# A non-local block on one core: another order at the first and last projection, pairs of tiles in the last image, joined buffers in the second pass

## The chip, the cores and the metric

The kernel runs on one core of a Trainium2 chip. The metric is the device time of one execution in microseconds (us), lower is better. A core has TensorE (PE, matrix products into PSUM), VectorE (DVE), ScalarE (ACT), GpSimd (POOL), SyncE (SP, which here only issues DMAs), and 16 DMA engines that all queues share.

## The reference

The input x is 16 images of 256 channels and 64 x 64 points (N = 4096), float32. Cut to what matters:

```python
g_x     = maxpool2(conv1x1(x, g_w, g_b))        # b, n=1024, 128
theta_x = conv1x1(x, theta_w, theta_b)          # b, n=4096, 128
phi_x   = maxpool2(conv1x1(x, phi_w, phi_b))    # b, 128, s=1024
f = einsum('bni,bis->bns', theta_x, phi_x)
f_div_C = softmax(f, axis=1)                    # over the 4096 points
y = einsum('bns,bsi->bni', f_div_C, g_x)
wy = conv1x1(y, W_w, W_b)
wy = batch_norm(wy)       # mean and variance over all 16 images
return wy + x
```

Because the batch norm needs all images, y is kept in DRAM and the output is made in a second pass.

## The kernel before

Every float32 operand of a product is split in a high part (a copy rounded to fp32r) and a low part (the rest), and a product is three matmuls (split_product, lines 451 to 453): high by low, low by high, high by high. High parts of the scores' exponentials are made by ACT (exp_hi, line 667), low parts by DVE for even j (exp_lo, line 941) and by POOL for odd j (line 1197).

An image b has K = 8 column blocks of 512 points (index k) and J = 8 rows of 128 pooled positions (index j); a tile is one (k, j), 128 x 512. `scores` holds [128, 8, 4096] exponentials of one image. For each image PE first runs projections(b): for each k, project (phi and g), theta and the transpose of g. Then main(b, b - 1) runs the scores of image b interleaved with the attention products of image b - 1 (attend), tile by tile. `ring_hi` and `ring_lo` have four slots of one tile, slot(j) = j % 4. After the last image's scores, main(None, B - 1) runs the attention of the last image alone.

Every engine has its own program, in an order written out by hand, and semaphores hold the programs together. What touches the change:

- **Projections, ACT** (lines 736 to 761): for each k the high part of phi (phi_hi, line 747), at k = 0 also the high part of the transposed y (yT_hi, line 711) of the image before, then theta (theta_hi, line 673, for k < 2, else stage_theta, line 682), then one exp of 128 x 2048. At k = 7 eight scaled_g_hi come first. After the loop follow exp_hi of tiles (0, 0) to (0, 3).
- **Projections, DVE** (lines 1005 to 1035): for each k a cast of x (line 883), which waits for x's DMA, phi_low (line 913), pool_phi (897), pool_g (905), copy_gT (918), for k < 2 theta_lo (924). At k = 7 four scaled_g_lo (985); after the loop phi_low, copy_gT, exp_lo(e, 0, 0) (941) and two scaled_g_lo. Then main begins with store_f (934) of score tile (0, 0), without which PE may not write the fifth score tile: there are four PSUM banks for scores.
- **PE**: theta(b, 1) waits for theta_lo(b, 0), as t_ps is one bank. attend(v, 0, 0) waits for gn_lo and the low part of tile (0, 0).
- **The last image**: for k = 0 DVE makes high and low parts (lines 1094 to 1103) in two halves of four tiles, between them softmax_factors; each high part of the second half waits until PE has read its slot. For k > 0 the work is as in main. copy_y(k - 1) (line 703, then a DMA store of 256 KB, line 706) stands at j = 1 of block k; there is one buffer y32, so it waits for the store before (y_out), and PE's transpose_y(k - 1) at s = 4 waits for it.
- **Second pass**: 64 pieces of 1024 columns; each loads y (512 KB) and two halves of x (512 KB each), makes W y, scales it on ACT, adds x on DVE and stores two times 512 KB. For four pieces the buffers are small tensors and a part of scores (spare); for the others they are eight sets in `scores`, piece n having the 512 columns n of six rows j, so that the 1024 columns of a piece lie in two runs of 2048 bytes per partition. FIRST is the order of the first 12 pieces, which are loaded as blocks of the last image come free (line 424); rounds t = 1 to 6 have eight pieces each and LAST has four. A set is loaded again when its stores have landed (line 432).

Of the kernel before, what the change touches and what calls it, by code (L numbers as in the profile page):

```python
# [21 lines left out]
def nonlocal_block_kernel(nc, x, wT, biases, g_bias_rows, WT, chan, ident_in, out, y_dram):  # L22
# [29 lines left out]
    with ctx:  # L52
# [83 lines left out]

        f_ps = ps("f_ps", [P, 4, NB])
# [91 lines left out]

        def wait_p_lo(eng, v, k, j):  # L230

            if j in POOL_J:
                wait(eng, p_lo_pool, blk(v, k) * NPOOL + (POOL_J.index(j) + 1))
            else:
                wait(eng, p_lo_dve, blk(v, k) * NDVE + (j - sum(q < j for q in POOL_J) + 1))

        def slot(j):
            return j % 4

# [57 lines left out]
        def exp_tile(k, j):  # L297
            return scores[:, j, k * NB:(k + 1) * NB]

# [44 lines left out]
        def _(sp):  # L344
# [58 lines left out]
            def load2(t, n, part):  # L403

                b, cols = in_dram(t, n)
                if part == 0:
                    sp.dma_start(y2[n], y_dram[b, :, cols].rearrange("p (h n) -> p h n", h=2)).then_inc(y2_in[n], 16)  # L407
                else:
                    sp.dma_start(x2[n][part - 1],  # L409
# [20 lines left out]
            with sp.Fori(1, ROUNDS) as t:  # L430
# [14 lines left out]
        def _(pe):  # L445
# [73 lines left out]
            def attend(v, k, j):  # L519
# [10 lines left out]
                s = slot(j)  # L530
                split_product(y_bank(v, k), [(gn_hi[:, j, :], gn_lo[:, j, :], ring_hi[:, s, :], ring_lo[:, s, :])],
# [113 lines left out]
        def _(act):  # L645
# [9 lines left out]
            def exp_hi(v, k, j):  # L655
# [3 lines left out]
                if k == 0 and j < 4:  # L659

                    if not (isinstance(v, int) and v == B - 1):
                        wait(act, theta_mm, blk(v + 1, K - 1 if slot(j) < 2 else K))
                    else:
                        wait(act, y_mm, tile(v, 0, j) - 3)
# [10 lines left out]
            def stage_theta(b, k):  # L675
# [6 lines left out]
                nc.scalar.activation(th32[:, k % 2, :], t_ps, ACT.Identity, bias=bias[:, 0:1]).then_inc(th_staged, 1)  # L682

# [52 lines left out]
            def projections(b, e=None, v=None):  # L736
# [5 lines left out]
                for k in range(K):  # L742
                    if e is not None and k == K - 1:
                        for j in range(J):
                            scaled_g_hi(e, 0, j)
                    wait(act, phi_pooled, blk(b, k) + 1)
# [4 lines left out]
                    if k < 2:  # L751
                        theta_hi(b, k)
                    else:
# [3 lines left out]
                if e is not None:  # L757
                    exp_hi(e, 0, 0)
                    exp_hi(e, 0, 1)
# [59 lines left out]
            def y2_hi(t, n):  # L819
# [3 lines left out]
                nc.scalar.activation(ring_hi[:, s:s + 2, :], y2[n], ACT.Identity).then_inc(y2_hi_made, 1)  # L823
# [11 lines left out]
            def store(t, n):  # L835
                act.wait_ge(x_added, before(t, n) * CH + CH)
                b, cols = in_dram(t, n)
                for c in range(CH):
                    act.dma_start(out_v[b, :, c, cols].rearrange("p (h n) -> p h n", h=2),
                                  x2[n][c]).then_inc(out_done[n], 16)  # L840
# [18 lines left out]
            with act.Fori(1, ROUNDS) as t:  # L859
# [386 lines left out]
```

## Time and profile before

| | |
|---|---|
| median of 3 runs | 2574.47 us (2572.56 to 2575.34) |
| the profiled execution | 2575.16 us, its span 2573.4 us |
| busy share of the span | PE 91%, DVE 76%, ACT 68%, POOL 45% |
| granted TensorE clock, mean | 0.966 of full speed |
| HBM traffic | 193.60 MB read, 125.83 MB written |

The span is the time from the first to the last instruction. It has three stages: one period of 133 us for each image, up to about 2090 us; the attention of the last image, up to about 2176 us; and the second pass. Busy time of PE counts pipelined matmuls with ends that are modelled, so idle gaps of PE are read from starts and from the list of waits. "[0.99 <-DVE th_lo L924]" behind a row says that the engine stood idle for 0.99 us before it and what ended that.

### The profile page before, as it was taken

The page shows a single profiled execution, that of the slowest core. Times are in us where ns is not written, and L with a number is a line of the kernel's source. Part 1 is how long each engine was busy: PE and PEld are TensorE (multiplying, and loading weights), DVE is VectorE, ACT ScalarE, POOL GpSimd, SP SyncE. Part 2 cuts the span into 40 slices and gives each one's busy share as a digit, 9 for nine tenths or more (in the row PEclk, how much of TensorE's full clock was granted, in tenths as well). Part 3 has the DMA queues.
Part 4 walks back from the last instruction along what each step waited for, and adds up shares of the span by engine and source line. Part 5 has one row for each costly group of instructions (what it writes and reads, how often), then busy time and mean ns, then how long its engine had stood idle before and what let it go on. Part 6 is the DMA issues. An engine that isn't in the chain of part 4 may idle for free.

```text
span 2573.4 us, 40219 instructions
## 1 busy us (share of the span) xinstructions
PE 2353.7 (91%) x10378; PEld 1878.5 (73%) x10378; DVE 1956.3 (76%) x4069; ACT 1739.6 (68%) x2737; POOL 1154.8 (45%) x836
## 2 busy tenths in 40 slices
PE   8999999999999999999999999999999978666565
PEld 7777787878787878787878787878788756544444
DVE  6886878787888887787878787878796966755555
ACT  2767676868686868676767676776767686655554
POOL 3455555555555555555555554555554535000000
PEclk9999999999999999999999999999999989987787
DMA  4212122221212121303031303131312127999999
GB/s 133 94 51 78 66 79 70 68 71 64 84 51 94 44 98 44 104 29 114 33 110 37 110 33 106 41 106 37 104 44 82 50 82 257 329 403 400 400 405 379
DMA packets 168920, 320.64 MB, mean 125 GB/s; under 512 B 13280, under 2 KB 13920, under 8 KB 168800
## 3 DMA queue, kind: packets, MB, share of 16 engines
q1 hardware_dynamic: 115808, 218.80, 24.8%
q10 hardware_dynamic: 52992, 100.68, 10.3%
q14 instruction: 98, 0.80, 0.1%
q8 instruction: 22, 0.36, 0.1%
HBM read 193.60 MB, written 125.83 MB: 124 GB/s over the span
## 4 chain that ended last, share of the span: by engine, by line
POOL 35%; issue 33%; SPq 10%; PE 10%; DVE 2%; DMA 2%; ACT 2%; POOLq 1%; ACTq 0%; DVEq 0%
POOL ring_lo L1197 23%; SPq L409 7%; POOL ring_lo L1179 6%; SPq L407 4%; POOL th_lo L1186 3%; POOL gn_lo L1179 2%; PE ty_ps L451 2%; PE f_ps L451 1%; PE ty_ps L453 1%; PE ty_ps L452 1%; PE f_ps L452 1%; PE f_ps L453 1%; DVE scores L1158 1%; DMA scores<-y_dram 1%; DMA y_dram<-y 1%
## 5 line engine op out<-in xcount | busy, mean ns | idle before, releaser
L1197 POOL TENSOR_TENSOR ring_lo<-scores,ring_hi 128x512 fp32r<-128x512 f32 x512 | 728.3, 1426 | 650.1 <-ACT ring_hi L667 632.8
L667 ACT ACTIVATE ring_hi<-scores 128x512 fp32r<-128x512 f32 x1016 | 604.3, 625 | 241.0 <-PE ty_ps L453 225.9
L934 DVE TENSOR_SCALAR_CACHE_REDUCE scores<-f_ps 128x512 f32<-128x512 f32 x1024 | 676.1, 683 | 92.8 <-PE f_ps L453 81.8
L941 DVE TENSOR_TENSOR ring_lo<-scores,ring_hi 128x512 fp32r<-128x512 f32 x512 | 507.7, 992 | 116.7 <-ACT ring_hi L667 115.0
L652 ACT ACTIVATE scores<-scores,neg_max 128x2048 f32<-128x2048 f32 x256 | 511.7, 2000 | 20.2 <-DVE neg_max L948 11.5
L451 PE MATMUL ty_ps<-ring_hi,gn_lo 128*128 128x512 f32 x1024 | 421.5, 412 | 30.3 <-DVE gn_lo L985 14.0
L451 PE MATMUL f_ps<-th_hi,phi_lo 128*128 128x512 f32 x1024 | 407.9, 398 | 13.3 <-DVE scores L934 13.3
L453 PE MATMUL ty_ps<-ring_hi,gn_hi 128*128 128x512 f32 x1024 | 402.2, 393 | 0.0
L452 PE MATMUL ty_ps<-ring_lo,gn_hi 128*128 128x512 f32 x1024 | 402.1, 393 | 0.0
L452 PE MATMUL f_ps<-th_lo,phi_hi 128*128 128x512 f32 x1024 | 400.8, 391 | 0.0
L453 PE MATMUL f_ps<-th_hi,phi_hi 128*128 128x512 f32 x1024 | 400.0, 391 | 0.0
L1179 POOL TENSOR_TENSOR ring_lo<-x_raw,ring_hi 128x512 fp32r<-128x512 f32 x160 | 223.1, 1410 | 139.1 <-DVE ring_hi L883 139.1
L451 PEld LDWEIGHTS ty_ps<-ring_hi,gn_lo 128*128 128x128 f32 x1024 | 193.4, 189 | 99.4 <-DVE ring_lo L941 31.1
L451 PEld LDWEIGHTS f_ps<-th_hi,phi_lo 128*128 128x128 f32 x1024 | 192.7, 188 | 65.8 <-DVE scores L934 22.4
L453 PEld LDWEIGHTS ty_ps<-ring_hi,gn_hi 128*128 128x128 f32 x1024 | 193.5, 189 | 42.7
L453 PEld LDWEIGHTS f_ps<-th_hi,phi_hi 128*128 128x128 f32 x1024 | 192.8, 188 | 42.8
L452 PEld LDWEIGHTS f_ps<-th_lo,phi_hi 128*128 128x128 f32 x1024 | 193.3, 189 | 35.3
L452 PEld LDWEIGHTS ty_ps<-ring_lo,gn_hi 128*128 128x128 f32 x1024 | 194.1, 190 | 32.1
L1186 POOL TENSOR_TENSOR th_lo<-th,th_hi 128x512 fp32r<-128x512 f32 x96 | 125.2, 1304 | 184.4 <-ACT th_hi L688 184.4
L451 PE MATMUL f_ps<-ring_hi,W_lo 128*128 128x512 f32 x128 | 74.7, 583 | 110.5 <-DVE ring_lo L1070 110.5
L1070 DVE TENSOR_TENSOR ring_lo<-scores,ring_hi 128x1024 fp32r<-128x1024 f32 x62 | 75.8, 1223 | 122.9 <-ACT ring_hi L823 122.9
L451 PE MATMUL f_ps<-ring_hi,w_lo 128*128 128x512 f32 x384 | 157.0, 409 | 9.3 <-DVE ring_lo L886 8.5
(134 smaller groups left out, 3757.7 us busy)
## 6 DMA issues: line engine op xcount, KB each, us to landing
scores<-x_dram SPq DMA_DIRECT2D x126, 512.0 KB, 15.6
out_dram<-scores ACTq DMA_DIRECT2D x126, 512.0 KB, 8.1
x_raw<-x_dram SPq DMA_DIRECT2D x97, 512.0 KB, 3.6
y_dram<-y ACTq DMA_DIRECT2D x128, 256.0 KB, 2.0
scores<-y_dram SPq DMA_DIRECT2D x62, 512.0 KB, 15.9
y_dram<-th SPq DMA_DIRECT2D x96, 256.0 KB, 2.1
th<-y_dram SPq DMA_DIRECT2D x96, 256.0 KB, 2.7
x_raw<-x_dram SPq DMA_DIRECT2D x64, 256.0 KB, 3.0
```

Of the source, the lines that this page charges most:

```text
L407: sp.dma_start(y2[n], y_dram[b, :, cols].rearrange("p (h n) -> p h n", h=2)).then_inc(y2_in[n], 16)
L409: sp.dma_start(x2[n][part - 1], x_v[b, :, part - 1, cols].rearrange("p (h n) -> p h n", h=2)).then_inc(x2_in[n], 16)
L451: nc.tensor.matmul(acc, a_lo, m_hi, start=start and i == 0, stop=False)
L452: nc.tensor.matmul(acc, a_hi, m_lo, start=False, stop=False)
L453: last = nc.tensor.matmul(acc, a_hi, m_hi, start=False, stop=stop and i == n - 1)
L652: nc.scalar.activation(cols, cols, ACT.Exp, bias=neg_max[:, h, j:j + 1], accum_out=half_sum[:, h, j:j + 1]).then_inc(exp_done, 1)
L667: nc.scalar.activation(ring_hi[:, slot(j), :], exp_tile(k, j), ACT.Identity).then_inc(p_hi_made, 1)
L934: nc.vector.tensor_scalar(exp_tile(k, j), f_ps[:, j % 4, :], 1.0, None, ALU.mult, ALU.max, accum_out=block_max[:, j, k:k + 1]).then_inc(f_ ...
L941: nc.vector.tensor_tensor(ring_lo[:, slot(j), :], exp_tile(k, j), f32(ring_hi[:, slot(j), :]), ALU.subtract).then_inc(p_lo_dve, 1)
L1179: last = nc.gpsimd.tensor_tensor(lo[:, c, :], x_raw[:, BUF[k], c, :], f32(hi[:, c, :]), ALU.subtract)
L1186: nc.gpsimd.tensor_tensor(lo, th32[:, k % 2, :], f32(hi), ALU.subtract).then_inc(th_lo_pool, 1)
L1197: nc.gpsimd.tensor_tensor(ring_lo[:, slot(j), :], exp_tile(k, j), f32(ring_hi[:, slot(j), :]), ALU.subtract).then_inc(p_lo_pool, 1)
```

## The change

1. **Projections of every image.** ACT makes the high parts of tiles (0, 0) and (0, 1) at k = 7 ahead of phi_hi instead of after the loop, and at k = 0 theta_hi ahead of phi_hi and yT_hi. DVE makes exp_lo(e, 0, 0) at k = 7, ahead of the scaled_g_lo, instead of after the loop.
2. **Last image.** High and low parts are made for two tiles at once (128 x 1024), in three pairs of buffers: ring slots 0 and 1, slots 2 and 3, and phi_hi with phi_lo, which are free by then. All low parts are DVE's; POOL has none.
3. **Second pass.** From round 1 on a piece's 1024 columns are one run of 4096 bytes per partition (whole). Such a buffer covers the old buffers of two neighbours n, n + 1, so round 1's loads wait for the stores of both.

```diff
+        def whole(n, part):
+            j = (CH + 1) * (n % 2) + part
+            return scores[:, j, (n // 2) * QT:(n // 2 + 1) * QT].rearrange("p (h n) -> p h n", h=2)
+
+        def y2_at(t, n):
+            return y2[n] if isinstance(t, int) and t == 0 else whole(n, 0)
...
+        def end_pair(k, j):
+
+            p = (k * J + j) // 2 % 3
+            if p == 2:
+                return tuple(t[:, :].rearrange("p (h n) -> p h n", h=2) for t in (phi_hi, phi_lo))
+            return ring_hi[:, 2 * p:2 * p + 2, :], ring_lo[:, 2 * p:2 * p + 2, :]
+
+        def wait_end_pair_free(eng, k, j):
+
+            eng.wait_ge(f_mm, tile(B, 0, 0))
+            eng.wait_ge(y_mm, tile(B - 1, k, j) - min(4, k * J + j))
...
-                sp.wait_ge(p_lo_pool, (blk(B - 1, n) + 1) * NPOOL)
-                sp.wait_ge(p_lo_dve, (blk(B - 1, n) + 1) * NDVE)
+                sp.wait_ge(p_lo_dve, LAST_LO + (n + 1) * J)
...
-            with sp.Fori(1, ROUNDS) as t:
+            for _, n in round_of(1):
+
+                if n % 2 == 0:
+                    sp.wait_ge(out_done[n], 16 * CH)
+                    sp.wait_ge(out_done[n + 1], 16 * CH)
+                for part in range(CH + 1):
+                    load2(1, n, part)
+            with sp.Fori(2, ROUNDS) as t:
...
+            def end_exp_hi(k, j):
+                wait_end_pair_free(act, k, j)
+                nc.scalar.activation(end_pair(k, j)[0], exp_pair(k, j), ACT.Identity).then_inc(p_hi_made, 2)
...
                     if e is not None and k == K - 1:
                         for j in range(J):
                             scaled_g_hi(e, 0, j)
+                        exp_hi(e, 0, 0)
+                        exp_hi(e, 0, 1)
+                    if k == 0:
+                        theta_hi(b, 0)
                     wait(act, phi_pooled, blk(b, k) + 1)
                     nc.scalar.activation(phi_hi[:, k * P:(k + 1) * P], phi_raw[:, k % 2, :], ACT.Identity,
                                          bias=bias[:, 1:2]).then_inc(phi_hi_made, 1)
                     if k == 0 and v is not None:
                         yT_hi(v, K - 1)
-                    if k < 2:
-                        theta_hi(b, k)
-                    else:
+                    if k == 1:
+                        theta_hi(b, 1)
+                    elif k:
                         stage_theta(b, k)
...
                 if e is not None:
-                    exp_hi(e, 0, 0)
-                    exp_hi(e, 0, 1)
                     exp_hi(e, 0, 2)
                     exp_hi(e, 0, 3)
...
-                            if k2 < K and (k2 > 0 or (j2 >= 4 and not last_image(v))):
+                            if last_image(v):
+                                if j % 2 == 0 and 0 < k2 < K:
+                                    end_exp_hi(k2, j2)
+                            elif k2 < K and (k2 > 0 or j2 >= 4):
                                 exp_hi(v, k2, j2)
...
+            def end_exp_lo(k, j):
+                dve.wait_ge(p_hi_made, tile(B - 1, k, j) + 2)
+                hi, lo = end_pair(k, j)
+                nc.vector.tensor_tensor(lo, exp_pair(k, j), f32(hi), ALU.subtract).then_inc(p_lo_dve, 2)
...
                     if e is not None and k == K - 1:
+                        exp_lo(e, 0, 0)
                         for j in range(4):
                             scaled_g_lo(e, 0, j)
                 phi_low(b, K - 1)
                 copy_gT(b, K - 1)
                 if e is not None:
-                    exp_lo(e, 0, 0)
                     scaled_g_lo(e, 0, 4)
                     scaled_g_lo(e, 0, 5)
...
-                for j in js:
-                    dve.wait_ge(y_mm, tile(B - 1, 0, j) - (3 if part else j))
-                    nc.vector.tensor_copy(ring_hi[:, slot(j), :], exp_tile(0, j)).then_inc(p_hi_made, 1)
-                for j in js:
-                    exp_lo(B - 1, 0, j)
+                for j in js[::2]:
+                    wait_end_pair_free(dve, 0, j)
+                    nc.vector.tensor_copy(end_pair(0, j)[0], exp_pair(0, j)).then_inc(p_hi_made, 2)
+                for j in js[::2]:
+                    end_exp_lo(0, j)
...
-            main(None, B - 1)
```

## Rows read from the trace of the kernel before

**Rows 1.** The page, its head

```profile
span 2573.4 us, 40219 instructions
```

**Rows 2.** By stage: busy of PE, PEld, DVE, ACT, POOL; clock, DMA share, GB/s

```profile
1431.40:1564.30 132.90, 130.31 (x599) 105.47 (x598) 106.59 (x240) 95.46 (x160) 72.22 (x53) 1.00 0.21 71
2112.00:2176.00 64.00, 54.73 (x237) 39.27 (x238) 41.08 (x47) 45.73 (x91) 41.29 (x28) 0.98 0.80 266
2197.00:2250.00 53.00, 36.21 (x136) 26.20 (x135) 39.38 (x34) 36.91 (x36) 0.00 (x0) 0.95 1.02 360
2250.00:2560.00 310.00, 192.31 (x582) 138.10 (x581) 173.10 (x147) 160.94 (x147) 0.00 (x0) 0.79 1.05 402
```

**Rows 3.** List of waits, whole span: engine line waited for: total, times, longest

```profile
PE f_ps L451 <- DVE scores L934: 14.0, 30, 1.1
...
PE ty_ps L451 <- DVE ring_lo L941: 12.6, 16, 0.9
...
PE ty_ps L451 <- DVE th_lo L924: 11.9, 15, 2.6
```

**Rows 4.** First projection of an image in order of time: start, us, instruction

```profile
1429.72 0.20 ACT L734 ACTIVATE corr<-shift_h 128x16 f32<-128x16 f32 x1
...
1430.39 0.68 DVE L905 TENSOR_REDUCE g_raw<-f_ps 128x128 f32<-128x512 f32 x1
...
1431.29 0.68 ACT L673 ACTIVATE th_hi<-ty_ps,bias 128x512 fp32r<-128x512 f32 x1
...
1432.01 0.75 DVE L924 SCALAR_TENSOR_TENSOR th_lo<-ty_ps,bias,th_hi 128x512 fp32r<-128x512 f32 x1 [0.94 <-ACT th_hi L673]
...
1432.81 0.50 PE L451 MATMUL ty_ps<-ring_hi,w_lo 128*128 128x512 f32 x1 [0.99 <-DVE th_lo L924]
```

**Rows 5.** Last projection and first tiles of the same image, the same columns

```profile
1460.85 1.14 DVE L985 SCALAR_TENSOR_TENSOR gn_lo<-gT,factor,gn_hi 128x128 fp32r<-128x128 f32 x4
...
1462.14 3.00 POOL L1197 TENSOR_TENSOR ring_lo<-scores,ring_hi 128x512 fp32r<-128x512 f32 x2 [10.37 <-ACT ring_hi L667]
...
1462.42 1.58 DVE L941 TENSOR_TENSOR ring_lo<-scores,ring_hi 128x512 fp32r<-128x512 f32 x1
...
1463.92 1.63 DVE L985 SCALAR_TENSOR_TENSOR gn_lo<-gT,factor,gn_hi 128x128 fp32r<-128x128 f32 x2
...
1465.47 0.68 DVE L934 TENSOR_SCALAR_CACHE_REDUCE scores<-f_ps 128x512 f32<-128x512 f32 x1
```

**Rows 6.** Preparation of the last image: last exp, last low parts

```profile
2106.42 1.99 ACT L652 ACTIVATE scores<-scores,neg_max 128x2048 f32<-128x2048 f32 x1
...
2108.05 2.35 DVE L941 TENSOR_TENSOR ring_lo<-scores,ring_hi 128x512 fp32r<-128x512 f32 x2
```

**Rows 7.** ACT's copies of y, first and last two of eight

```profile
2117.03 0.67 ACT L703 ACTIVATE y<-ty_ps,pivot 128x512 f32<-128x512 f32 x1
...
2166.90 0.69 ACT L703 ACTIVATE y<-ty_ps,pivot 128x512 f32<-128x512 f32 x1 [2.04 <-DMA y_dram<-y]
...
2175.03 0.69 ACT L703 ACTIVATE y<-ty_ps,pivot 128x512 f32<-128x512 f32 x1 [4.26 <-issue]
```

**Rows 8.** Stores of y in the last image's stage, by tile

```profile
DMA to landing us min/median/max: 2.0/6.1/10.5
```

**Rows 9.** The page, groups: a pair of tiles on DVE

```profile
L1070 DVE TENSOR_TENSOR ring_lo<-scores,ring_hi 128x1024 fp32r<-128x1024 f32 x62 | 75.8, 1223 | 122.9 <-ACT ring_hi L823 122.9
```

**Rows 10.** DMA, 2069 to 2078 us: four loads, 4096-byte runs, slices of 0.225 us

```profile
GB/s 0 0 0 73 109 218 328 255 237 237 146 255 237 328 328 310 218 273 237 273 237 346 346 291 492 364 510 364 455 382 437 401 310 200 109 55 0 0 0 0
DMA packets 577, 2.11 MB, mean 234 GB/s; under 512 B 64, under 2 KB 64, under 8 KB 576
```

**Rows 11.** DMA of 2300 to 2500 us, 2048-byte runs

```profile
DMA packets 41534, 80.09 MB, mean 400 GB/s; under 512 B 2434, under 2 KB 2434, under 8 KB 41534
```

**Rows 12.** SP, first loads of round 1, n = 0 and n = 1

```profile
2195.06 0.38 SPq L407 DMA_DIRECT2D scores<-y_dram  x1
...
2208.06 0.37 SPq L407 DMA_DIRECT2D scores<-y_dram  x1
```

More of the change, by code:

```diff
@@ L134, in nonlocal_block_kernel, with x2_at @@
         assert len(spare) == (CH + 1) * NEXTRA
+        def whole(n, part):
[3 more added lines that the diff above has]
+            return y2[n] if isinstance(t, int) and t == 0 else whole(n, 0)
+        def x2_at(t, n, c):
+            return x2[n][c] if isinstance(t, int) and t == 0 else whole(n, 1 + c)
         f_ps = ps("f_ps", [P, 4, NB])
@@ L238, in slot, with probs @@
             return j % 4
+        def end_pair(k, j):
[6 more added lines that the diff above has]
+            eng.wait_ge(y_mm, tile(B - 1, k, j) - min(4, k * J + j))
+        def probs(v, k, j):
+            if last_image(v):
+                hi, lo = end_pair(k, j)
+                return hi[:, j % 2, :], lo[:, j % 2, :]
+            return ring_hi[:, slot(j), :], ring_lo[:, slot(j), :]
         LOADS = K
@@ L298, in exp_tile, with exp_pair @@
             return scores[:, j, k * NB:(k + 1) * NB]
+        def exp_pair(k, j):
+            return scores[:, j:j + 2, k * NB:(k + 1) * NB]
         def first_image(b):
@@ L529, in attend @@
                 wait_p_lo(pe, v, k, j)
-                s = slot(j)
-                split_product(y_bank(v, k), [(gn_hi[:, j, :], gn_lo[:, j, :], ring_hi[:, s, :], ring_lo[:, s, :])],
+                split_product(y_bank(v, k), [(gn_hi[:, j, :], gn_lo[:, j, :], *probs(v, k, j))],
                               j == 0, j == J - 1).then_inc(y_mm, 1)
@@ L659, in exp_hi @@
                 if k == 0 and j < 4:
-                    if not (isinstance(v, int) and v == B - 1):
-                        wait(act, theta_mm, blk(v + 1, K - 1 if slot(j) < 2 else K))
-                    else:
-                        wait(act, y_mm, tile(v, 0, j) - 3)
+                    wait(act, theta_mm, blk(v + 1, K - 1 if slot(j) < 2 else K))
                 else:
@@ L858, in _ @@
             second(None, FIRST, (1, 0))
-            with act.Fori(1, ROUNDS) as t:
+            second((0, NBUF - 1), round_of(1), (2, 0))
+            with act.Fori(2, ROUNDS) as t:
                 second((t - 1, NBUF - 1), round_of(t), (t + 1, 0))
@@ L1041, in main @@
                             k2, j2 = (k, j + 1) if j + 1 < J else (k + 1, 0)
-                            if k2 == k and not (k == 0 and last_image(v)):
+                            if last_image(v):
+                                if j2 % 2 == 0 and 0 < k2 < K:
+                                    end_exp_lo(k2, j2)
+                            elif k2 == k:
                                 exp_lo(v, k2, j2)
@@ L1048, in main @@
                         if v is not None and j == J - 1:
-                            if k < K - 1:
+                            if k < K - 1 and not last_image(v):
                                 exp_lo(v, k + 1, 0)
```

19 lines of the change are left out of this document (11 added, 8 removed).

## The prediction

> **What bounds the kernel now.** I read the span first [rows 1], then the busy times by stage [rows 2]. One image's period of 132.9 us has PE busy for 130.31 us at full granted clock, so up to about 2090 us only PE's idle gaps can be won. The reader is to see next which gaps these are [rows 3]: three waits come about once per image. In order of time they are theta of tile 1 waiting for DVE's th_lo (11.9 us in 15 gaps), attend(v, 0, 0) waiting for DVE's first low part (12.6 us in 16), and scores waiting for store_f (14.0 us in 30). In the stage of the last image, 2112 to 2176 us, PE is busy for 54.73 of 64 us and the other engines for less, so its chains of waits set the pace. From 2250 us on the DMA share is 1.05 at 402 GB/s while PE has 192.31 us of work in 310, DVE 173.10 and ACT 160.94: this stage is DMA. The stretch before it, 2197 to 2250 us, has a share of 1.02 with only 360 GB/s.
>
> **Part 1a, theta first at the first projection.** In [rows 4] the chain is: DVE's reduction, phi_hi, yT_hi, theta_hi on ACT at 1431.29, th_lo on DVE at 1432.01, PE at 1432.81 after 0.99 us idle. ACT is free once the small exp of corr is done at 1429.72 + 0.20 = 1429.92, and theta's product is ready, so theta_hi can end at about 1430.6. DVE then takes th_lo behind g_raw, which ends at 1430.39 + 0.68 = 1431.07. So th_lo starts 0.94 us earlier. phi_hi waits for DVE's phi_raw anyway, and moves by under 0.1 us. The idle per image is 11.9 / 15 = 0.79 us on average, and the first matmul behind a gap takes 0.50 instead of 0.39 us, 0.11 more. Nearly all of that goes, less about 0.1 us where th_lo still ends after PE comes. That is 0.8 us for each of 15 projections: **-12 us**, bounds -14 (all idle and the slow starts) and -6 (half, if x's DMA, behind which DVE's whole order waits, is next).
>
> **Part 1b, exps and low part earlier at the last projection.** This is where I expect no gain. DVE works without a pause from 1460.85 to 1466.15 [rows 5]: four gn_lo, phi_lo, a copy, the low part of tile (0, 0), two gn_lo, and store_f of score tile (0, 0) at 1465.47. The change puts the low part at the head, so attend(v, 0, 0) no longer waits (0.8 us on average, [rows 3]). But it adds and removes nothing, and store_f stays last. PE comes to the fifth score tile sooner and waits there for the same store_f: the wait moves from one row of [rows 3] to another. Two things can shift this sum. The low part took 1.58 us and two gn_lo took 1.63, while four took 1.14 a moment before, and both long ones lie beside POOL's two low parts (3.00 us together). So DVE loses about 0.9 and 1.1 us to POOL here. After the change ACT makes the high part of tile (0, 1) at about 1460.3 instead of 1462.1, and POOL starts then, so DVE meets the same two POOL operations, once at the low part and once between the gn_lo. Third, attend(v, 0, 1) now ends about 1 us sooner, ACT's next high parts too, and POOL's third operation (tile (0, 5)) starts at about 1465.5 instead of 1466.5. DVE's next gn_lo and the low part of tile (0, 2) come at 1466.0 and stand behind it, and PE needs that low part at 1467.1. I get it at 1467.6, a loss of some 0.4 us per image: **+6 us** for 15. Bounds: the best is that both waits go, (12.6 + 14.0 / 2) / 16 = 1.2 us and two slow starts of 0.11 per image, -21 us; the worst of ordinary cases is one whole POOL operation in the path, 1.5 us less the 0.5 already hidden, +15 us. I take +6 as it is nearest to the rows of DVE's unbroken work.
>
> That POOL and DVE stop each other is read from these durations. The Trainium skill, page SBUF — State Buffer, section Who interferes with whom, states that a VectorE instruction with two SBUF inputs and a GpSimd instruction that reads SBUF block each other fully, in the order of their issue. By that rule the trace agrees: 1.58 us is the rest of POOL's first operation and the low part's own time, not a slower low part. It speaks against bringing POOL's work forward.
>
> **Part 2, the last image.** Preparation: DVE's second pair of low parts ends at 2108.05 + 2.35 = 2110.40, although the last exp ends at 2106.42 + 1.99 = 2108.41 [rows 6], and the softmax factors stand behind both. The second half's first pair now has its own buffers, so DVE can finish before the last exp: **-2 us**, bounds 0 and -2. Then eight blocks: copies of y start at 2117.03 first and at 2175.03 last, 58.0 us for seven periods, 8.3 us each [rows 7]. In pairs DVE has per block four operations of 1.22 us [rows 9] and one of 0.7, 5.6 us, ACT about 6, and POOL drops out with its 41.29 us and with the stops that it gives DVE. What is late next is PE: 54.73 of 64 us busy [rows 2], so at most 9.3 us can go. Three pairs of buffers let ACT be two pairs ahead, against four single slots before. The other limit is the store of y: there is one y32, ACT waited 2.04 us for it at 2166.90, the 4.26 us at 2175.03 have no releaser in the trace, and landing takes 6.1 us in the median and up to 10.5 [rows 8], since the loads of the second pass fill the same DMA engines. Copy and issue add about 1.2 us, so this chain allows 7.3 us per block in the median. 8.3 to 7.3 in seven periods gives **-7 us**, bounds 0 and -9. The loads are issued once a block's low parts are made, which comes sooner now; their total is the same.
>
> **Part 3, the second pass.** 52 of the 64 pieces are in joined buffers (6 rounds of 8, and 4). Each moves 5 x 512 KB = 2.62 MB, together 136 MB, at 402 GB/s 339 us. The trace has four loads with runs of 4096 bytes: 2.11 MB in 576 packets of which 64 are tiny, so 512 of 4096 bytes [rows 10]; this shows that joined runs do become single packets. After their start these reach 492, 364, 510, 364, 455, 382, 437 and 401 GB/s in eight slices, mean 426, against 400 to 402 with 2048-byte packets [rows 2, 11]. A factor 402 / 426 on 339 us would be -19 us, the one bound; eight short slices are a weak sample, though, and the burst's own mean is 234 GB/s with its start. The other bound is 0. I take the middle, **-10 us**. SP's and ACT's issues are no limit: they take 0.38 us when the queue is free [rows 12], and ACT's, DVE's and PE's work per piece stays as it is.
>
> The Trainium skill, page DMA: Bandwidth & Descriptors, section iDMA fabric — 4 AXI ports for 8 engines, asymmetric across TPBs, gives 408.7 GB/s for a single load stream with 4 KiB rows. By that figure the joined runs would win, as an estimate, under 6 us and not 10; the eight slices lie above it, their burst's mean far below.
>
> Against that, round 1. Its load for n = 0 was issued at 2195.06 and that for n = 1 at 2208.06 [rows 12]; now both wait for the store of set 1. One piece's loads, 1.57 MB, start some 8 to 13 us later while the DMA engines have only stores, and that capacity is lost as everything behind is DMA: 1.57 MB at 402 GB/s is **+4 us**, bounds 0 (what is left keeps the engines full) and +8 (again at n = 2). The wait stands at the head of SP's queue and holds all loads of round 1, but FIRST has 12 pieces in SBUF, which last through the stretch up to about 2250 us [rows 2].
>
> **The sum** against the profiled execution (2575.16 us, its span 2573.4, so 1.8 lies around the span): 2575.2 - 12 + 6 - 2 - 7 - 10 + 4 = 2554.2. It stood 0.7 above the median 2574.47, which gives 2553.5.
>
> **Rivals.**
> - *Both waits of the last projection go* (1b at -15 to -21 instead of +6). For it: PE waits in both rows. Against: DVE's unbroken work. 2553.5 - 24 = 2530.
> - *The bytes and not the packets are the limit*, or the joined runs still go in 2048-byte pieces: no gain in part 3. For it: a share of 1.05 already. 2563.5. The skill's page would have it near this one.
> - *The store of y keeps the last image's pace*: earlier loads queue ahead of the stores, 8.3 us stay. For it: [rows 7, 8]. 2560.5.
> - *Slower than before*: at each of 15 last projections, POOL's operations brought forward get in ahead of DVE's gn_lo and store_f. One costs 1.5 us. The change turns slower once more than (12 + 2 + 7 + 10 - 4) / 15 = 1.8 us per image are lost; two operations, 3.0 us, make +45 - 27 = +18, or 2592. Against: only POOL's third operation can newly fall there, as the fourth needs PE to have read a slot first.
>
> **How the numbers follow.** The sum as it stands has 0.48, both waits gone 0.12, part 3 at nothing 0.18, the stores' pace 0.14, slower 0.04; 0.04 is left for mixtures that end near no change. The range reaches over the second to the fourth and the bounds of 1a, without most of the first rival and the last: 2532 to 2567. A measurement of this kernel tells some 0.2%, 5 us, from no change. Only the last case and the mixtures are beyond 2569: faster 0.91, within 0.05, slower 0.04.
>
> **What the profile would show.** 1a: the wait of theta for th_lo falls from 11.9 us to under 3. 1b: the wait for L941 is nearly gone and the one for store_f grows to 20 us or more; if it stays at 14, the rival holds. Part 2: copies of y 7.3 us apart, and no POOL after 2090. Part 3: packets fall by some 33,000, and GB/s over the last 300 us is 414 or so. Wrong it would be above all if POOL's place in 1b is other than I put it, as 15 images multiply each 0.1 us by 15.

## The result and the profile after

The changed kernel takes 2550.44 us (median of 4 runs, 2549.83 to 2551.52) beside 2573.98 us before (4 runs): a ratio of 0.9908, interval 0.9893 to 0.9923, or -23.5 us. Its profiled span is 2548.0 us against 2573.4 [rows 1]. The head of its page and its line of packets:

```profile
span 2548.0 us, 40110 instructions
...
DMA packets 135640, 320.64 MB, mean 126 GB/s; under 512 B 13280, under 2 KB 13920, under 8 KB 135520
```

I cut both traces at two places that both have: ACT's copy of y for the last block of image 14, and the Sqrt that ends the last image.

| stretch | before | after | difference |
|---|---|---|---|
| start to that copy (the images) | 2089.3 | 2071.5 | -17.8 |
| copy to Sqrt (last image) | 94.6 | 89.4 | -5.3 |
| Sqrt to end (second pass) | 389.4 | 387.1 | -2.3 |

These are the two profiled executions. The one before was 1.2 us above its median and the one after 0.6 below, so the spans differ by 25.3 us where the medians differ by 23.5.

The stages of [rows 2] after the change, by the windows view (busy of PE, PEld, DVE, ACT, POOL; clock, DMA share, GB/s):

```profile
1418.40:1550.80 132.40, 130.34 (x602) 106.27 (x601) 107.97 (x242) 95.29 (x161) 71.61 (x53) 1.00 0.21 72
2090.00:2153.00 63.00, 54.04 (x238) 41.22 (x239) 41.97 (x53) 43.67 (x67) 0.00 (x0) 0.95 0.82 269
2174.00:2227.00 53.00, 36.87 (x137) 26.64 (x137) 38.98 (x34) 36.25 (x34) 0.00 (x0) 0.94 0.94 342
2227.00:2537.00 310.00, 195.41 (x587) 141.63 (x586) 176.03 (x149) 162.96 (x148) 0.00 (x0) 0.80 1.02 410
```

An image takes some 0.8 us less (133.1 us before and 132.3 after, mean distance of starts from image 3 to image 15), POOL is out of the last image, and the same 310 us of the second pass move 410 GB/s instead of 402, while the 53 us ahead of them move 342 instead of 360. The list of waits for the names of [rows 3]:

```profile
PE ty_ps L494 <- DVE gT L967: 20.6, 13, 1.6
...
PE f_ps L494 <- DVE scores L983: 5.4, 16, 0.7
...
PE ty_ps L494 <- DVE th_lo L973: 0.3, 1, 0.3
```

The wait for th_lo is gone. Of the other two, one has shrunk to 5.4 us, the other has left the list as the cause, and a row that was not there before has 20.6 us in 13 gaps. First projection, as in [rows 4]:

```profile
1416.98 0.68 ACT L712 ACTIVATE th_hi<-ty_ps,bias 128x512 fp32r<-128x512 f32 x1
...
1417.25 0.68 DVE L954 TENSOR_REDUCE g_raw<-f_ps 128x128 f32<-128x512 f32 x1
...
1417.85 0.74 DVE L973 SCALAR_TENSOR_TENSOR th_lo<-ty_ps,bias,th_hi 128x512 fp32r<-128x512 f32 x1
...
1418.82 0.39 PE L494 MATMUL ty_ps<-ring_hi,w_lo 128*128 128x512 f32 x1
```

th_lo starts right behind g_raw, ends at 1418.59, and PE passes without idle time and at 0.39 us. Last projection of the same image, as in [rows 5]:

```profile
1446.64 1.44 DVE L990 TENSOR_TENSOR ring_lo<-scores,ring_hi 128x512 fp32r<-128x512 f32 x1
...
1448.01 2.16 DVE L1039 SCALAR_TENSOR_TENSOR gn_lo<-gT,factor,gn_hi 128x128 fp32r<-128x128 f32 x4
...
1448.14 1.35 POOL L1254 TENSOR_TENSOR ring_lo<-scores,ring_hi 128x512 fp32r<-128x512 f32 x1 [0.61 <-ACT ring_hi L706]
...
1450.35 0.28 DVE L967 TENSOR_TENSOR gT<-ty_ps,g_bias 128x128 f32 x1
...
1450.76 0.49 PE L494 MATMUL ty_ps<-ring_hi,gn_lo 128*128 128x512 f32 x1 [1.60 <-DVE gT L967]
...
1451.07 0.68 DVE L983 TENSOR_SCALAR_CACHE_REDUCE scores<-f_ps 128x512 f32<-128x512 f32 x1
```

The first attention product needs y_ps, which the transposed g shares, so it waits for DVE's copy of gT(7). Before, that copy stood right ahead of the low part, which began at 1462.42:

```profile
1462.22 0.28 DVE L918 TENSOR_TENSOR gT<-ty_ps,g_bias 128x128 f32 x1
```

Now the low part (1.44 us beside POOL's first operation) and four gn_lo (2.16 beside its second, 1.14 before) stand ahead of it. Copies of y in the last image, first and last three, as in [rows 7]:

```profile
2098.03 0.69 ACT L746 ACTIVATE y<-ty_ps,pivot 128x512 f32<-128x512 f32 x1 [1.42 <-PE ty_ps L496]
...
2136.43 0.69 ACT L746 ACTIVATE y<-ty_ps,pivot 128x512 f32<-128x512 f32 x1 [1.27 <-DMA y_dram<-y]
...
2145.20 0.69 ACT L746 ACTIVATE y<-ty_ps,pivot 128x512 f32<-128x512 f32 x1 [2.22 <-DMA y_dram<-y]
...
2151.97 0.69 ACT L746 ACTIVATE y<-ty_ps,pivot 128x512 f32<-128x512 f32 x1 [3.01 <-PE ty_ps L496]
```

They come (2151.97 - 2098.03) / 7 = 7.7 us apart, 8.3 before. The DMA view of 200 us of the second pass in slices of 5 us, first the slices of the kernel before in the stretch of [rows 11], then the changed kernel:

```profile
GB/s 407 355 407 407 387 408 406 408 407 406 409 408 382 408 369 393 407 408 408 407 408 404 381 406 407 341 408 406 408 408 408 407 408 386 407 401 404 407 406 407
...
GB/s 366 415 418 374 412 408 420 420 419 419 388 408 406 364 392 406 419 420 420 419 420 389 420 419 419 419 419 420 419 419 420 410 420 415 415 420 419 420 419 421
DMA packets 22610, 82.32 MB, mean 412 GB/s; under 512 B 2516, under 2 KB 2516, under 8 KB 22610
```

SP's first loads of round 1, n = 0, 1 and 2, as in [rows 12]:

```profile
2180.48 0.34 SPq L444 DMA_DIRECT2D scores<-y_dram  x1
...
2183.36 0.55 SPq L444 DMA_DIRECT2D scores<-y_dram  x1
...
2202.14 0.33 SPq L444 DMA_DIRECT2D scores<-y_dram  x1
```

With nearly half the packets the rate of an undisturbed slice is up by 3%. The price: the first load of round 1 is issued 19.6 us after the Sqrt (2180.48 - 2160.90), before 11.1 us (2195.06 - 2183.97). The load for n = 1 comes no later than before (22.5 us against 24.1), the one for n = 2 does (41.2 against 34.9).

### The profile page after: what moved, and what is told of

The parts are those of the page before. It is cut to its first block, busy times and chain, and to the rows that moved or that the text cites. A ratio compares the mean times of both kernels' runs of the same rounds, so it can differ in the third digit from the quotient of the medians.

```text
span 2548.0 us, 40110 instructions
## 1 busy us (share of the span) xinstructions
PE 2342.7 (92%) x10378; PEld 1882.5 (74%) x10378; DVE 1960.6 (77%) x4065; ACT 1731.7 (68%) x2709; POOL 1096.1 (43%) x804
## 4 chain that ended last, share of the span: by engine, by line
PE 74%; SPq 10%; DVE 7%; issue 3%; DMA 2%; ACT 2%; DVEq 1%; ACTq 1%; POOL 0%
PE f_ps L494 12%; PE f_ps L496 12%; PE f_ps L495 12%; PE ty_ps L494 11%; PE ty_ps L496 11%; PE ty_ps L495 11%; SPq L446 6%; SPq L444 3%; DVE scores L983 2%; PE cov_ps L581 2%; DVE gn_lo L1039 2%; PE cov_ps L591 2%; DVE scores L1215 1%; DMA scores<-y_dram 1%; ACT scores L694 1%
## 5 line engine op out<-in xcount | busy, mean ns | idle before, releaser
L1254 POOL TENSOR_TENSOR ring_lo<-scores,ring_hi 128x512 fp32r<-128x512 f32 x480 | 669.5, 1397 | 622.4 <-ACT ring_hi L706 622.4
L706 ACT ACTIVATE ring_hi<-scores 128x512 fp32r<-128x512 f32 x960 | 571.4, 623 | 244.2 <-PE ty_ps L496 231.8
L990 DVE TENSOR_TENSOR ring_lo<-scores,ring_hi 128x512 fp32r<-128x512 f32 x480 | 474.1, 988 | 94.6 <-ACT ring_hi L706 92.8
L494 PE MATMUL ty_ps<-ring_hi,gn_lo 128*128 128x512 f32 x1004 | 408.4, 407 | 35.2 <-DVE gT L967 20.6
L495 PE MATMUL ty_ps<-ring_lo,gn_hi 128*128 128x512 f32 x1004 | 393.2, 392 | 0.0
L496 PE MATMUL ty_ps<-ring_hi,gn_hi 128*128 128x512 f32 x1004 | 393.0, 391 | 0.0
L746 ACT ACTIVATE y<-ty_ps,pivot 128x512 f32<-128x512 f32 x128 | 87.9, 687 | 106.8 <-PE ty_ps L496 103.3
```

The costliest lines, as they stand in the source:

```text
L494: nc.tensor.matmul(acc, a_lo, m_hi, start=start and i == 0, stop=False)
L495: nc.tensor.matmul(acc, a_hi, m_lo, start=False, stop=False)
L496: last = nc.tensor.matmul(acc, a_hi, m_hi, start=False, stop=stop and i == n - 1)
L706: nc.scalar.activation(ring_hi[:, slot(j), :], exp_tile(k, j), ACT.Identity).then_inc(p_hi_made, 1)
L746: nc.scalar.activation(y32[:, :], y_bank(v, k), ACT.Identity, bias=pivot[:, 1:2], accum_out=y_sum[:, par(v), k:k + 1]).then_inc(y_copied, 1)
L990: nc.vector.tensor_tensor(ring_lo[:, slot(j), :], exp_tile(k, j), f32(ring_hi[:, slot(j), :]), ALU.subtract).then_inc(p_lo_dve, 1)
```

## Experiments

Each was timed beside the kernel before, whose medians there were 2574.6 to 2575.9 us; the ratios are to those. Where a run is compared with the changed kernel, that is with the 2550.44 us above; the kernel before read up to 1.9 us higher in these experiments than there, so such a difference is no surer than that. "Images", "last image" and "second pass" are the stretches of the table above.

**Part 1a alone (kernel before).**

```diff
+                    if k == 0:
+                        theta_hi(b, 0)
                     wait(act, phi_pooled
...
-                    if k < 2:
-                        theta_hi(b, k)
-                    else:
+                    if k == 1:
+                        theta_hi(b, 1)
+                    elif k:
```

> The kernel before with part 1a alone: ScalarE makes theta_hi of tile 0 ahead of phi_hi and yT_hi. Theory (the first-projection chain ScalarE, VectorE, TensorE is shortened and nothing takes its place): the first projection's gap of 0.5 to 1.2 us goes in 15 images and image 2's gap of 2.8 us shrinks, -12 to -14 us; the two gaps of the last projection stay. Rival (x's DMA, behind which VectorE's order waits, is next): -6 us at most. Second rival: the whole -18 us that the images' stage gained comes from here.

2561.21 us, ratio 0.9946 (0.9929 to 0.9962), -13.6 us; the images 12.9 us shorter. Its waits:

```profile
PE f_ps L451 <- DVE scores L936: 13.9, 30, 1.1
PE ty_ps L451 <- DVE ring_lo L943: 12.6, 16, 0.9
PE ty_ps L451 <- DVE th_lo L926: 1.4, 1, 1.4
```

Only the th_lo row falls; the other two are those of [rows 3]. The step does what it says, alone.

**Part 1b alone (kernel before).** exp_hi of tiles (0, 0) and (0, 1) and exp_lo(e, 0, 0) stand ahead of the scaled g:

```diff
+                        exp_lo(e, 0, 0)
                         for j in range(4):
                             scaled_g_lo(e, 0, j)
...
-                    exp_lo(e, 0, 0)
```

> The kernel before with part 1b alone: first high parts and first low part earlier at the last projection. Theory: VectorE's work up to store_f is the same, so images 3 to 15 gain nothing (the gap ahead of the first attention product grows to about 2 us, that ahead of the fifth score tile goes); but in images 1 and 2 the kernel before had GpSimd's third operation fall between VectorE's scaled_g_lo, some 2.5 us each, and that goes: -4 to -6 us. Rival (the prediction's): +6 us, 0.4 per image. Rival: both waits go, -15 us or more.

2574.38 us, ratio 0.9997 (0.9987 to 1.0006): nothing, neither my forecast of +6 nor the -4 to -6 of the theory above.

```profile
PE ty_ps L451 <- DVE gT L918: 20.6, 13, 1.6
PE ty_ps L451 <- DVE th_lo L924: 13.6, 15, 2.4
PE f_ps L451 <- DVE scores L934: 5.4, 16, 0.7
```

The wait for gT is there without the rest of the change, so 1b makes it. In PE's starts of images 3 and later, the time from the first score product to the first attention product grows from 3.89 to 4.72 us (medians), and from there to the second matmul of the 11th score product it falls from 11.11 to 10.3: a wash. Images 1 and 2 gain some 2.3 us each there against the trace of the kernel before. That trace has a fall of the granted clock in each of the two (shown below), and without a fall the same images gain some 0.8 us. The projections of image 2 take 38.79 us, before 37.45. Here the granted clock is 0.50 from 231.5 us on for 3.4 us, and part 2 alone, whose images are those of the kernel before, has the same (232.9 us, 38.66 us). At the start of image 3 the run is 3.0 us ahead (356.59 against 359.62), at the end of the images 1.1 us. From image 3 on it takes 1731.7 us against 1729.7, but three other runs with the old images take 1731.0 to 1731.7, so no price of 1b is seen there.

**Parts 1a and 1b together (kernel before).** Both diffs.

> The kernel before with part 1 alone, both of its edits together (theta's high part first at the first projection, and the first exponentials and the first low part ahead of the scaled g at the last projection), without parts 2 and 3. Apart they gave -13.6 us (theta first) and -0.4 us (low part first). In the changed kernel the images took 17.8 us less than before. Theory (the two edits help each other: the second frees the bad order of images 1 and 2, 4 to 5 us, only if the first projection doesn't give it back): -17 to -19 us against before, time 2555.5 to 2557.5. Rival (the two add up and the rest of the 17.8 us comes from elsewhere in the change): -14 us, time 2560.5.

2558.55 us against 2575.9, ratio 0.9936 (0.992 to 0.9953): -17.4 us by medians, -16.5 by the ratio. That is nearer to the theory, though -14, the rival, lies in the interval. By the traces it is 3.1 us ahead of 1a alone at the start of image 3 (354.58 against 357.64), and it keeps that. One trace of each doesn't decide it, though. The kernel before and the runs of part 2 alone, part 3 alone and the pair wait alone have the same images, and their image 3 starts at 359.62, 359.14, 358.53 and 355.40 us. So 1b together with 1a is worth about 3 us, and that the two help each other is not shown. What 1b removes is seen in the kernel before, image 1 (POOL, DVE, then a window of PE):

```profile
125.26 3.15 POOL L1197 TENSOR_TENSOR ring_lo<-scores,ring_hi 128x512 fp32r<-128x512 f32 x2 [10.24 <-ACT ring_hi L667]
...
125.88 2.68 DVE L985 SCALAR_TENSOR_TENSOR gn_lo<-gT,factor,gn_hi 128x128 fp32r<-128x128 f32 x2
...
129.09 1.28 DVE L985 SCALAR_TENSOR_TENSOR gn_lo<-gT,factor,gn_hi 128x128 fp32r<-128x128 f32 x1
...
131.12 0.47 PE L451 MATMUL ty_ps<-ring_hi,gn_lo 128*128 128x512 f32 x1 [0.88 <-DVE ring_lo L941]
```

```profile
131.80:135.20 3.40, 3.40 (x10) 2.68 (x9) 3.40 (x10) 1.12 (x2) 0.00 (x0) 0.50 0.01 2
```

Two gn_lo take 2.68 us and one takes 1.28, each about a POOL operation long. PE idles twice, and after that the granted clock is 0.50, 1.2 GHz, for 3.4 us. The same comes in image 2 at 268.4 us. The pair-wait run, which has the same images, has the same two gaps of PE in image 1 and no such stretch. The window that stands as far behind the gaps there:

```profile
132.50:135.90 3.40, 3.40 (x17) 2.81 (x16) 3.40 (x10) 1.59 (x3) 0.99 (x1) 1.00 0.01 2
```

From the first score product to that 32nd score matmul, image 1 takes 17.3 us with the fall and 15.7 without, and 14.9 with 1b. Five traces have this order of images 1 and 2, ten such places, and the fall stands at four. Nine traces have the order of 1b or one of the later orders there, and it stands at none of eighteen.

**Part 2 alone (kernel before).** The last image in pairs of tiles with pair buffers, parts 1 and 3 left out; its core:

```diff
+            def end_exp_hi(k, j):
+                wait_end_pair_free(act, k, j)
+                nc.scalar.activation(end_pair(k, j)[0], exp_pair(k, j), ACT.Identity).then_inc(p_hi_made, 2)
```

> The kernel before with part 2 alone: the last image in pairs of tiles, GpSimd out of it. Theory from the changed kernel's trace: -5 us (94.6 to 89.4 us from the last copy of y of image 14 to the root), copies of y some 7.7 us apart. Rival (the prediction's size): -9 us. Rival (stores of y set the pace as before): -2 us.

2570.86 us, ratio 0.9981 (0.9971 to 0.999), -3.9 us by medians and -4.9 by the ratio; the last image 94.64 to 89.60, as in the changed kernel.

**Part 3 alone (kernel before).** Joined buffers, with the pair wait of round 1:

```diff
+        def y2_at(t, n):
+            return y2[n] if isinstance(t, int) and t == 0 else whole(n, 0)
...
+                if n % 2 == 0:
+                    sp.wait_ge(out_done[n], 16 * CH)
+                    sp.wait_ge(out_done[n + 1], 16 * CH)
```

> The kernel before with part 3 alone: joined buffers with 4096-byte runs from round 1 on, with the wait for both stores in round 1. Theory: the plateau of the DMA rate rises from 408 to 420 GB/s, but part is lost at round 1 and at the end: -2 to -3 us in all. Rival (the prediction's size): -6 us. Rival (bytes, not packets, are the limit): +2 to +4 us.

2572.72 us, ratio 0.9992 (0.9982 to 1.0001), -2.1 us, which by itself is not clear of no change; second pass 387.1. The traces agree on a small gain: five with this second pass take 386.9 to 388.6 us for it, five with the old one 388.1 to 391.5, 1.5 us more in the mean. The three parts add up: -17.4 - 3.9 - 2.1 = -23.4, measured -23.5. Each of them is uncertain by 2 to 4 us, so that they meet to 0.1 is luck.

**The pair wait alone, old buffers (kernel before).** Only the last three lines of that diff.

> The kernel before with one thing of part 3 alone: its old buffers and 2048-byte runs, but round 1's loads wait for the stores of two neighbouring sets, as the joined buffers need. Theory: the DMA engines lack loads for some us after the first stores, +3 to +4 us; with part 3 as a whole at -2 us the longer runs by themselves bring some -6 us. Rival: the wait costs nothing, as the stage is bound later on, and the longer runs bring no more than -2 us.

2578.69 us, ratio 1.0016 (1.0007 to 1.0026), +4.1 us; second pass 393.7. Its loads of round 1 for n = 0, 2 and 4 come 9.2, 8.2 and 6.5 us later after the Sqrt than before (20.3, 43.1 and 60.3 us), and 60 us after it 17.1 MB have moved against 18.3. So the longer runs by themselves give 2.1 + 4.1 = 6.2 us, a difference of two runs whose intervals lie apart; the five second passes above are 6.2 us shorter than this one in the mean, too.

**gT first (changed kernel).** To test whether the new wait is worth what it shows:

```diff
-                        for j in range(4):
-                            scaled_g_lo(e, 0, j)
+                        scaled_g_lo(e, 0, 0)
                 phi_low(b, K - 1)
                 copy_gT(b, K - 1)
+                if e is not None:
+                    for j in range(1, 4):
+                        scaled_g_lo(e, 0, j)
```

> The changed kernel with VectorE's last copy of g (and the last phi_lo) moved ahead of three of the four scaled_g_lo. Theory: in the changed kernel the first attention product waits for this copy (1.8 us); now it starts about 1.3 us sooner, but store_f of the first score tile comes at the same time as before and takes the wait over: the gap splits in two again, and 0 to -0.4 us per image, 0 to -6 us, is won. Rival (the copy alone sets it): -1.3 us per image, -19 us.

2545.2 us, ratio 0.9883 (0.9866 to 0.9899), -5.2 us against the changed kernel's 2550.44. Its waits:

```profile
PE ty_ps L494 <- DVE gT L967: 10.3, 13, 0.8
...
PE f_ps L494 <- DVE scores L983: 8.1, 30, 0.7
```

Half of the wait goes (10.3 us) and 2.7 us of it turn up at store_f. By the medians of PE's starts the two segments are 3.93 + 10.78 us against 4.71 + 10.33: -0.33 us per image, -5 for 15.

**store_f first as well.** Of the gn_lo, two stay at the projection and six go behind the store_f of tiles 0 to 4.

> As the kernel before it in this list, and six of the eight scaled_g_lo stand behind store_f of the first score tiles. Theory (VectorE's row of work up to store_f is what the last projection waits for): about four scaled_g_lo of 0.27 us leave that row, so 0.8 to 1.2 us per image, -12 to -18 us against the changed kernel, if GpSimd's operations do not fall into it. Rival (GpSimd's operation takes the place): 0 to -5 us.

2552.01 us, ratio 0.9908 (0.9891 to 0.9924): +1.6 us against the changed kernel, where I had expected -12 or more. The segments are 3.93 + 11.25.

```profile
1454.77 1.45 DVE L1039 SCALAR_TENSOR_TENSOR gn_lo<-gT,factor,gn_hi 128x128 fp32r<-128x128 f32 x1
1454.77 1.29 POOL L1253 TENSOR_TENSOR ring_lo<-scores,ring_hi 128x512 fp32r<-128x512 f32 x1 [2.88 <-ACT ring_hi L706]
...
1458.22 0.77 DVE L1039 SCALAR_TENSOR_TENSOR gn_lo<-gT,factor,gn_hi 128x128 fp32r<-128x128 f32 x1
...
1460.52 0.51 PE L494 MATMUL ty_ps<-ring_hi,gn_lo 128*128 128x512 f32 x1 [0.42 <-DVE ring_lo L990]
```

The store_f of tile (0, 0) comes 1.05 us earlier than in the two kernels before it, as meant, but PE gets nothing from it. One gn_lo beside POOL's third operation takes 1.45 us, as one does in the changed kernel; in the kernel with gT first it takes 0.77. Two more now stand ahead of the low part that PE takes up at 1460.52, one of them 0.77 us long, and PE waits there, where neither of the other two kernels has a wait. Small operations can't be spread at will here; the place decides what they cost.

**Spare sets last in round 0 (changed kernel).**

```diff
-        FIRST = [(0, n) for e in range(NEXTRA) for n in (e, NBUF + e)] + [(0, n) for n in range(NEXTRA, NBUF)]
+        FIRST = [(0, n) for n in range(NBUF + NEXTRA)]
```

> The changed kernel with the second pass's first 12 pieces in another order: the eight in scores first, the four in spare buffers last, so that two neighbouring sets come free one after the other. Theory (round 1's late loads cost DMA time): loads of round 1 start some 5 us sooner and the 53 us stretch with 342 GB/s comes nearer to 400: -3 to -6 us against the changed kernel. Rival (the late start is made up for anyway): within 1 us.

2544.4 us, ratio 0.9881 (0.9865 to 0.9898), -6.0 us; second pass 387.1 to 381.3. The stretch from 20 to 60 us after the Sqrt, and SP's first loads of pairs 0 and 1 of round 1:

```profile
2181.60:2221.60 40.00, 25.37 (x101) 18.07 (x100) 30.09 (x26) 26.64 (x25) 0.00 (x0) 1.00 1.04 406
```

```profile
2177.64 0.34 SPq L444 DMA_DIRECT2D scores<-y_dram  x1
...
2195.44 0.33 SPq L444 DMA_DIRECT2D scores<-y_dram  x1
```

The same stretch of the changed kernel:

```profile
2180.90:2220.90 40.00, 24.36 (x97) 17.52 (x97) 28.96 (x25) 26.34 (x25) 0.00 (x0) 1.00 0.99 364
```

The first loads come 16.0 and 33.8 us after the Sqrt (2161.64) instead of 19.6 and 41.2, and 406 GB/s run where 364 did. The kernel before moves 362 GB/s in the same 40 us (2204 to 2244), so most of this loss was there already; the change had added to it, and the order takes back more than the change had cost.

**A second buffer for y in the last image (changed kernel).** Odd blocks have a buffer and a semaphore of their own:

```diff
+        def y_kept(v, k):
+            return y33 if last_image(v) and k % 2 else y32[:, :]
```

> The changed kernel with a second buffer for the copy of y in the last image: odd blocks go through a buffer of their own with a semaphore of their own, so that a copy waits for the store of two blocks earlier. In the changed kernel three copies waited by the trace: 1.27 and 2.22 us for the store (blocks 5 and 6) and 3.01 us for PE (block 7). Theory (the store is a small limit, PE's row of products the main one): those two waits go, part of it comes back as a wait for PE, -2 to -3.5 us against the changed kernel, 2547 to 2548.5. Rival (the store's pace set the whole last image after block 3): the copies come 7.0 us apart, -5 us or more, 2545 or less. If the copies are bound by PE alone: 0 to -1 us.

2548.61 us, ratio 0.9899 (0.9883 to 0.9916), -1.8 us by medians, which by itself tells nothing; its last image is 86.3 us against 89.4. Last three copies:

```profile
2136.67 0.69 ACT L760 ACTIVATE raw<-ty_ps,pivot 128x512 f32<-128x512 f32 x1 [0.22 <-PE ty_ps L503]
2143.47 0.69 ACT L760 ACTIVATE y<-ty_ps,pivot 128x512 f32<-128x512 f32 x1 [0.24 <-PE ty_ps L503]
2150.23 0.69 ACT L760 ACTIVATE raw<-ty_ps,pivot 128x512 f32<-128x512 f32 x1 [3.00 <-PE ty_ps L503]
```

Now they are 6.8 us apart and each waits for PE alone. The store of y cost the changed kernel about 3 us in its last blocks: the last image takes 88.5 to 89.6 us in all six traces with this part of the change and one buffer, and 86.3 and 85.3 in the two with two.

**gT first and spares last together.**

> The changed kernel with two edits that gained apart: the copy of gT of the last projection ahead of three of the four scaled g (-5.2 us alone), and in the first round of the second pass the eight pieces that reuse old buffers ahead of the four spare ones (-6.0 us alone). They lie in different stages (images, second pass), so the theory is that they add up: -11 us against the changed kernel, 2539.5 (2537.5 to 2541.5). Rival (each gain came from the alignment of the tail with what stands before it): -6 to -8 us, 2542.5 to 2544.5.

2538.51 us (2535.12 to 2540.79), ratio 0.9852 (0.9835 to 0.9868): 11.9 us below the changed kernel, the sum of the two within what such a measurement tells. This is the fastest version of the study.

**All of it, and gT also ahead of phi's low part.**

```diff
+                copy_gT(b, K - 1)
                 phi_low(b, K - 1)
-                copy_gT(b, K - 1)
```

> The same two edits, with the second y buffer of the last image, and with the copy of gT also ahead of phi's low part at the last projection (with phi's low part ahead of it, that one took 1.37 us beside an operation of GpSimd, and TensorE still waited 0.81 us for the copy of gT). Theory: the first product of the attention stage then waits for nothing of the last projection but the score stores, up to 0.6 us less in some images but the next gap takes half of it, -2 to -5 us for that, -2 to -3 us for the y buffer: 2532 to 2536. Rival (GpSimd's operation takes the copy of gT in its turn instead): as the run with both edits less the y buffer's 2 to 3 us, 2537.

2551.71 us, ratio 0.9909 (0.9892 to 0.9926): 13.2 us above the run before it, where I had expected 2 to 6 below. The y buffer did its part (last image 85.3 us against 89.5). The images are 14.6 us longer: segments 2.96 + 12.65 against 3.93 + 10.79.

```profile
1457.59 0.50 PE L501 MATMUL f_ps<-th_hi,phi_lo 128*128 128x512 f32 x1 [0.70 <-DVE scores L998]
1457.64 1.31 POOL L1271 TENSOR_TENSOR ring_lo<-scores,ring_hi 128x512 fp32r<-128x512 f32 x1 [2.17 <-ACT ring_hi L713]
1457.72 1.77 DVE L1005 TENSOR_TENSOR ring_lo<-scores,ring_hi 128x512 fp32r<-128x512 f32 x1
...
1459.55 0.76 PE L501 MATMUL ty_ps<-ring_hi,gn_lo 128*128 128x512 f32 x1 [0.99 <-DVE ring_lo L1005]
```

(The last matmul is 0.76 us long since the granted clock falls in this image, one of 15; the collision stands in all of them.) PE gets through its first product 0.97 us sooner, so ACT's high parts and POOL's third operation come sooner too, and that one starts 0.08 us ahead of DVE's low part of tile (0, 2), which PE needs: 1.77 us instead of 0.68. It is the very collision that I had named for +6 in the prediction.

## Why the prediction was right or wrong, point by point

| term | forecast | measured |
|---|---|---|
| 1a | -12 | -13.6 alone |
| 1b | +6 | -0.4 alone, about -3 beside 1a |
| part 2, preparation and blocks | -2, -7 | -1.2, -4.1 in the traces; -3.9 alone |
| part 3, longer runs | -10 | -6.2, by two runs |
| pair wait of round 1 | +4 | +4.1 alone |
| sum | -21 | -23.5 |

The time forecast was 3.1 us too high. The sum is better than its terms, and that is luck: parts 2 and 3 were taken 8 to 9 us too large, 1b some 6 to 9 us too high. The chances of the first four cases add up to 0.92 and not to the 0.91 that I gave for faster.

**1a** was right in mechanism and size: the projections of images 3 and later fell from 35.48 to 34.67 us (medians), which is the 0.8 us of the forecast.

**1b.** "It adds and removes nothing, and store_f stays last" held for the sum: 4.71 + 10.33 against 3.89 + 11.11 us. But the step "the wait moves from one row to another", to store_f, failed. The wait went to the copy of gT(7), which I had listed as "a copy" in DVE's order without asking who waits for it; the check that I gave (20 us or more at store_f, or else the rival) would have told the reader the wrong thing, as store_f fell to 5.4 us and the rival didn't hold. The +6 was that POOL's third operation would block the low part of tile (0, 2). In the changed kernel it doesn't: I had PE through its first attention product 1 us sooner, but gT makes it 0.8 us later (4.71 against 3.89), and POOL with it. In the last run above, where gT no longer holds PE, the collision comes. The gain in images 1 and 2 wasn't in the sum at all: I had read a single image in the middle, and these two ran in another order. With images 1 and 2 the start of image 3 came 6.7 us sooner (359.62 to 352.95), of which up to 4.2 is what traces with the same images differ by.

**Part 2.** The mis-sized term is the eight blocks: 7.7 us apart and not 7.3, 4.1 us won and not 7. Two copies still waited 1.27 and 2.22 us for the store of y, and with a second buffer the mean is (2150.23 - 2099.30) / 7 = 7.3. The preparation gained 1.2 instead of 2: from the copy of image 14 to the first of the last image 27.7 us before and 26.5 after. After the last copy nothing changed (8.9 us to the Sqrt in both).

**Part 3.** The mis-sized term is the rate: 410 GB/s in the changed kernel's 310 us from 2227 on, against the 414 that I gave. (Over the last 300 us as such, with the end of the stores in them, it is 402, and 397 before.) 339 us x (1 - 402 / 410) = 6.6 us is what these rates give, and the runs show 6.2. I took the middle between nothing and a mean of eight slices; the slices of the whole stage at the top are 419 to 421 now and were 406 to 409, so the gain at the plateau is 3%, and a part of the time is below it in both. The Trainium skill, page DMA: Bandwidth & Descriptors, section iDMA fabric — 4 AXI ports for 8 engines, asymmetric across TPBs, gives 408.7 GB/s for one load stream with 4 KiB rows; loads and stores together go beyond that here in an undisturbed slice. My estimate from that figure, under 6 us, was nearer to the gain than my 10, though the rates here are others; it would have the time 4.4 us from my sum and 5.6 from the rival without a gain, so "near this one" said too much. The rival of no gain falls: with the same bytes and fewer packets the stage is shorter. Packets fell by 33,280 as forecast (33,000).

**The pair wait** had the right size. The reason was half right: not one piece's loads come late but those of the first of each pair, n = 0, 2 and 4 (n = 2 I had only in the bound of +8), and 1.2 MB are behind after 60 us against the 1.57 of my sum. The other order of the sets gave 6.0 us, more than the wait cost.

## What to carry to other kernels

When a wait is about to go, list everything that stands between the engine and its next instruction, with the place of each in the order of the engine that makes it, small copies out of PSUM too; the next wait is the one whose maker now has the most queued ahead of it. On an engine that shares SBUF with GpSimd, judge an order by where the other's operations land, try neighbouring orders on the chip, and keep in mind that an edit that makes the matmuls earlier can move a collision onto the path. Before a difference of 3 us between two traces is explained, look how far traces of the same instructions lie apart: 4.2 us here at the start of image 3.

## What was unexpected in the hardware

VectorE's operations with two SBUF inputs next to GpSimd's last as long as that one's rest and their own: gn_lo 0.34 us alone, 1.28 to 1.45 beside a POOL operation of 1.3. The Trainium skill, page SBUF — State Buffer, section Who interferes with whom, states such a block of a VectorE instruction with two SBUF inputs; the trace agrees, and an 0.08 us later start is enough to pay for it in full (1.77 us above). At 0.02 us the order can't be read from the starts: in image 1 of the kernel before a low part that starts at 125.28, behind POOL at 125.26, takes its 0.68.

Some short waits of PE cost more than themselves: in image 1 of the kernel before, after gaps of 1.51 and 1.27 us from start to start, the granted clock stood at 0.50 for 3.4 us (ten matmuls 0.43 us apart, not 0.23), which cost 1.6 us. The gaps alone don't decide it. The pair-wait run has 1.51 and 1.26 us in image 1 and no fall. In the last run above the fall stands in one image of 15 with the gaps of its neighbour. A gap of 1.99 us once per image in the changed kernel was followed by no fall in any. What sets them apart stays open.

Of a rate that is up for 290 us not all arrived at the end in the changed kernel: 300 us after the Sqrt it had moved 116.0 MB, the one before 114.4, 370 us after it 145.2 and 142.7, 2.5 MB or 6 us ahead; at the end 2.3 us of it were left. It moved 330 GB/s in its last 37 us, the kernel before 363. With the spare sets last it arrived: 3.5 MB ahead after 370 us, and the end came 8.1 us sooner.
